# Gated scan: filler products of TensorE laid out anew, the multiply by 1 - z ahead of x, the far product behind xr

**Profile.** One profiled execution on the slowest core, in us unless ns is written; L12 is line 12 of the kernel. 1 busy time (PEld: TensorE's weight loads), 2 busy tenths in 40 slices (PEclk: granted clock), 3 DMA queues, 4 the chain that ended last, 5 costly groups with the idle time before them and its releaser, 6 DMA issues. The chain is left out here.

```text
span 1436.0 us, 25346 instructions
## 1 busy us (share of the span) xinstructions
PE 1137.8 (79%) x7716; PEld 804.0 (56%) x7716; DVE 934.5 (65%) x2891; ACT 530.7 (37%) x1234; POOL 540.8 (38%) x785
## 2 busy tenths in 40 slices
PE   8999999999999986999846662247866875875783
PEld 5655656656566643999735552144644654654562
DVE  3676867767676862144457875807776776776776
ACT  3444444444444440131214443852232222322221
POOL 2333334333343330011125666505534533551653
PEclk9999999999999995565667775565555556555555
DMA  4010101101010002100010000572433523354221
GB/s 131 1 64 1 63 16 47 47 17 63 0 63 0 20 0 64 25 0 0 0 70 30 29 0 0 146 282 49 116 71 102 133 64 115 86 105 122 56 57 45
DMA packets 53059, 82.56 MB, mean 57 GB/s; under 512 B 14902, under 2 KB 27590, under 8 KB 52454
## 3 DMA queue, kind: packets, MB, share of 16 engines
q1 hardware_dynamic: 50374, 80.43, 20.0%
q10 hardware_dynamic: 2592, 0.97, 0.3%
HBM read 58.24 MB, written 8.81 MB: 47 GB/s over the span
## 5 line engine op out<-in xcount | busy, mean ns | idle before, releaser
L294 POOL TENSOR_TENSOR zh<-z,h 128x512 f32<-128x512 f32 x64 | 95.0, 1484 | 245.2 <-ACT z L237 245.2
L375 DVE SCALAR_TENSOR_TENSOR n_pre<-ps,b_hh,r 128x512 f32<-128x512 f32 x80 | 59.6, 745 | 83.9 <-ACT r L235 83.3
L1415 ACT ACTIVATE ps<-ps,bias 128x64 f32<-128x64 f32 x128 | 37.1, 290 | 204.4 <-PE ps L1618 204.4
L1618 PE MATMUL ps<-x_near,wh 128*32 128x64 f32 x2048 | 82.8, 311 | 26.4 <-DVE x_near L1501 23.7
L385 DVE TENSOR_TENSOR n<-n,z 128x512 f32<-128x512 f32 x80 | 70.4, 880 | 43.8 <-ACT n L247 43.1
L235 ACT ACTIVATE r<-ps,b_rz 128x512 f32<-128x512 f32 x80 | 55.0, 687 | 118.5 <-PE ps L504 118.5
L1618 PE MATMUL ps<-xr,wh 128*32 128x64 f32 x1024 | 56.0, 312 | 53.8 <-DVE xr L1545 53.6
L1470 POOL TENSOR_TENSOR sums<-sums,far 128x256 f32<-128x256 f32 (+7 forms) x116 | 87.8, 757 | 18.7 <-DVE sums L1561 18.7
L1454 POOL TENSOR_TENSOR x_near<-x_near,coefs 128x64 f32<-128x64 f32 x124 | 39.6, 320 | 135.4 <-DVE x_near L1535 72.1
L1606 PE MATMUL ps<-x_fm,wx 128*128 x256 | 77.4, 448 | 13.6 <-issue 8.8
L237 ACT ACTIVATE z<-ps,b_rz 128x512 f32<-128x512 f32 x80 | 55.0, 687 | 82.3 <-PE ps L508 82.3
(11 more groups left out here) (216 smaller groups left out, 2869.8 us busy)
## 6 DMA issues: line engine op xcount, KB each, us to landing
coefs<-near_coefs SPq DMA_DIRECT2D x16, 320.0 KB, 7.1
coefs<-near_coefs SPq DMA_DIRECT2D x16, 288.0 KB, 7.4
h_in<-in_x_fm SPq DMA_DIRECT2D x16, 256.0 KB
x_rows<-in_x_nm SPq DMA_DIRECT2D x16, 256.0 KB
adj<-in_adj_nm SPq DMA_DIRECT2D x16, 256.0 KB, 8.9
X<-in_x_nm SPq DMA_DIRECT2D x8, 512.0 KB, 4.3
x_in<-X SPq DMA_DIRECT2D x16, 256.0 KB, 2.3
staged<-X SPq DMA_DIRECT2D x8, 512.0 KB, 3.0
```

The source lines that it names most:

```text
L294: nc.gpsimd.tensor_tensor(zh[:, s, :], z[:, s, :], src[:, s, :], ALU.mult).then_inc(zh_ready, 1)
L375: nc.vector.scalar_tensor_tensor(out=n_pre[:, s, :], in0=ps[:, HN[s], :], scalar=b_hh[:, 2:3], in1=r[:, s, :], op0=ALU.add, op1=ALU.mult). ...
L1618: one = nc.tensor.matmul(ps[rows, bank, column], wh[:, which, rows], moving, start=False, stop=True, skip_group_check=True)
```

**Starting point.**

| what | value |
|---|---|
| median time | 1433.83 us |
| the profiled execution's own time | 1437.91 us |
| its span in the trace | 1436.0 us |
| mean granted TensorE clock, as a share of full speed | 0.732 |
| busy: PE, DVE, ACT, POOL | 79%, 65%, 37%, 38% |
| xr (L1545) in the scan: instructions, first and last start | 128, 973.3 and 1417.0 us |
| the third span, mean time from x to x (L1501): first block, second block | 2.77 us, 3.02 us |
| the far product (L1514): 9 rows, 2 rows | 0.76 us, 0.29 us |
| from the start of one operation of VectorE to the next, where the second waits for nothing | 0.13 us |
| from the start of late (L1499) to the start of x (L1501) | 0.27 us |
| from the start of xr to the start of late, where late waits for hc | 1.17 to 1.19 us |

**Reference program.**

```python
def step(h, i):
    x = jnp.take(h_e, i, axis=1)
    row = jnp.take(norm_adjT, i, axis=1)
    x_par = jnp.einsum('bj,bjd->bd', row, h)
    iou = x @ W_ioux.T + b_ioux + x_par @ W_iouh.T + b_iouh
    r, z = jnp.split(iou, 2, axis=1)
    r, z = (jax.nn.sigmoid(r), jax.nn.sigmoid(z))
    hc = jnp.tanh(x @ W_coux.T + b_coux + x_par * r @ W_couh.T + b_couh)
    h_new = z * x_par + (1.0 - z) * hc
    h = jax.lax.dynamic_update_slice(h, h_new[:, None, :], (0, i, 0))
    return (h, None)
h_out, _ = jax.lax.scan(step, h_e, jnp.arange(n))
```

**Patch.** In `after_tanh`, the multiply by 1 - z (`fresh`) moves from behind x_par(n + 1) to between `late` and x_par(n + 1). The far product leaves `after_tanh` for a function of its own, `reach_far`, which is called behind the next node's xr. On TensorE the fillers get new places: "ahead" ones stand between the z gate and the candidate's product, "behind" ones after the candidate's product. `tanh_of_x` moves from behind the candidate of odd nodes, where it waited for hc, to ahead of the candidate of even nodes, whose columns it opens.

```diff
@@ -1497,20 +1497,25 @@
                 if n + 1 < SPAN:
                     dve.wait_ge(near_z_ready, step)
                     nc.vector.tensor_tensor(late, near_z, hc[:, n % 2], ALU.mult).then_inc(late_ready, 1)
+                nc.vector.scalar_tensor_tensor(out=fresh[:], in0=gate_column(Z, n), scalar=1.0, in1=hc[:, n % 2],
+                                               op0=ALU.subtract, op1=ALU.mult, reverse0=True).then_inc(fresh_ready, 1)
+                if n + 1 < SPAN:
                     dve.wait_ge(late_ready, step)
                     nc.vector.tensor_tensor(x_par(n + 1), early[:], late, ALU.add).then_inc(x_ready, 1)
-                nc.vector.scalar_tensor_tensor(out=fresh[:], in0=gate_column(Z, n), scalar=1.0, in1=hc[:, n % 2],
-                                               op0=ALU.subtract, op1=ALU.mult, reverse0=True).then_inc(fresh_ready, 1)
                 if s == 0:
                     dve.wait_ge(h_turned, span * BLOCKS + p + 1)
                 dve.wait_ge(zx_ready, turn)
                 dve.wait_ge(fresh_ready, turn)
                 nc.vector.tensor_tensor(h_new[:, p % 2, s], fresh[:], zx, ALU.add).then_inc(h_ready, 1)
+
+            def reach_far(span, n):
+
+                p, s = divmod(n, S)
                 if FARS[n] > 0:
                     if n > 1:
 
                         dve.wait_ge(far_added, span * REST_NODES + n - 1)
-                    dve.wait_ge(h_ready, turn)
+                    dve.wait_ge(h_ready, span * SPAN + n + 1)
                     nc.vector.tensor_tensor(far[:, n % 2, 0:FARS[n]], coef(n, 1, FARS[n]),
                                             h_new[:, p % 2, s].unsqueeze(1).broadcast_to([P, FARS[n], B]),
                                             ALU.mult).then_inc(far_ready, 1)
@@ -1543,6 +1548,8 @@
                     dve.wait_ge(r_ready, turn)
                     dve.wait_ge(x_ready, turn)
                     nc.vector.tensor_tensor(xr[:], x_par(n), gate_column(R, n), ALU.mult).then_inc(xr_ready, 1)
+                    if n:
+                        reach_far(span, n - 1)
                     dve.wait_ge(z_ready, turn)
                     if n + 1 < SPAN:
                         dve.wait_ge(near_x_ready, step)
@@ -1639,9 +1646,10 @@
                                               h_new[:, p % 2].rearrange("p n (b g) -> p g n b", g=NG)[:, g], identity[:])
                 one.then_inc(h_turned, 1)
 
-            gate_slots = {2: (0,), 3: (1,), 4: (2,), 5: (3,), 6: (4, 5), 7: (6, 7)}
-            spread_slots = {1: {3: (0,), 4: (1,), 5: (2,), 6: (3,)},
-                            2: {3: (0, 1), 4: (2, 3), 5: (4, 5), 6: (6, 7)}}
+            gates_ahead = {7: (5,)}
+            gates_behind = {2: (0, 1, 2), 6: (3, 4), 7: (6, 7)}
+            spreads_ahead = {1: {3: (0,), 5: (3,)}, 2: {3: (0,), 5: (5,)}}
+            spreads_behind = {1: {3: (1,), 4: (2,)}, 2: {3: (1, 2), 4: (3, 4), 5: (6, 7)}}
 
             with pe.Fori(0, P // SPAN) as span:
                 for chunk in range(8):
@@ -1684,13 +1692,22 @@
                         pe.wait_ge(fresh_ready, turn - 1)
                     gate(1, Z[p % 2], column, x_par(n)).then_inc(z_done, 1)
                     nearest = BLOCK_PAIRS.index((p - 1, p)) if p else None
+                    distant = [(pair, g) for pair, (k, target) in enumerate(BLOCK_PAIRS) if target == p + 1 and k < p
+                               for g in range(NG)]
+                    if n and s % 2 == 0:
+                        tanh_of_x(block, s)
                     if p and s == 1:
                         if p > 1:
                             pe.wait_ge(corr_added, corrections_before(span, p, s))
                         pe.wait_ge(h_nm_ready, 2 * block - 1)
                         spread(span, nearest, 0, REACH - S)
-                    if p and s == 2:
-                        spread(span, nearest, 3, REACH - S)
+                    if s == 3 and p in spreads_ahead:
+                        pe.wait_ge(corr_added, corrections_before(span, p, s))
+                    for at in spreads_ahead.get(p, {}).get(s, ()):
+                        spread(span, *distant[at], 0)
+                    if p + 1 < BLOCKS:
+                        for chunk in gates_ahead.get(s, ()):
+                            gates_of_x(block + 1, chunk, (R[(p + 1) % 2], Z[(p + 1) % 2]))
                     pe.wait_ge(xr_ready, turn)
                     gate(2, C, slice(n % 2 * B, (n % 2 + 1) * B), xr[:]).then_inc(c_done, 1)
                     if p and s == 0:
@@ -1703,19 +1720,12 @@
                         spread(span, nearest, 1, REACH - S)
                         pe.wait_ge(h_nm_ready, 2 * block)
                         spread(span, nearest, 2, REACH - S)
-                    distant = [(pair, g) for pair, (k, target) in enumerate(BLOCK_PAIRS) if target == p + 1 and k < p
-                               for g in range(NG)]
-                    if s == 3 and p in spread_slots:
-                        pe.wait_ge(corr_added, corrections_before(span, p, s))
-                    for at in spread_slots.get(p, {}).get(s, ()):
-                        pair, g = distant[at]
-                        spread(span, pair, g, 0)
+                        spread(span, nearest, 3, REACH - S)
+                    for at in spreads_behind.get(p, {}).get(s, ()):
+                        spread(span, *distant[at], 0)
                     if p + 1 < BLOCKS:
-                        for chunk in gate_slots.get(s, ()):
+                        for chunk in gates_behind.get(s, ()):
                             gates_of_x(block + 1, chunk, (R[(p + 1) % 2], Z[(p + 1) % 2]))
-                    if s % 2 and n + 1 < SPAN:
-                        pe.wait_ge(hc_ready, turn)
-                        tanh_of_x(block, s + 1)
                 turn_block(span, BLOCKS - 1)
```

**After the run.** New time over old: 1.0142, so slower.

The changed kernel took 1454.29 us, the median of 4 runs (1452.56 to 1456.18), beside 1434.18 us for the kernel before (1432.98 to 1434.64, 4 runs). The ratio is 1.0142, with a 95% interval of 1.0123 to 1.016: about 20 us slower. The profiled execution took 1452.56 us.

A forecast was written before the change was run, and what follows sets the result against it. It took a dependent chain from x to the next x, no engine being full, to bound each of 128 scan steps. A net 2 to 3 us more per span, 8 to 12 over four, gave 1444 us, range 1430 to 1456.

The forecast's parts named there:

- a step would cost 2.5 us plus the far product: Scan steps: with the far product behind xr, its route becomes the longer one in nearly all steps having one.
- The part from xr to x: Scan step: issue, far product, GpSimd's add, early, late, then x; 1.34 us plus the product.
- the part from x to xr: Scan step: the stretch from x to xr, put at about 1.2 us.
- its term for the fourth block of each span: Fourth block of each span: slightly better, with fewer far rows; no separate size given.
- the first was put at 0.26 us more per step: First block: a step costs on average 3.03 us against 2.77 before.
- the second at 0.13: Second block: corrections wait for the same sum and come on top; about 3.15 us against 3.02.
- The third was said to be level: Third block of each span: should be level, no gain or loss.
- the chain through GpSimd's add: Behind xr: early needs the far product's first row, added first by GpSimd; 0.08 us to GpSimd and 0.32 there.
- The multiply by 1 - z ahead of x: VectorE, ahead of x: fills a gap between two dependent operations, worth almost nothing.
- The filler delays: TensorE, every second step: tanh_of_x ahead of the gates delays them roughly 0.3 us; over 64 steps, 19 us.

**Why the prediction had the direction right and half the size.**

**The main cause.** The far product (0.22 to 0.76 us of VectorE, in 120 of 128 steps) was taken from a place where most of its length lay beside the chain, ahead of xr while TensorE and ScalarE made the gate r, and put into a place where all of it is on the chain, between xr and the next x. Over the scan's steps the way from x to xr became 38.2 us shorter (177.2 to 139.0), the way from xr to the next x 55.9 us longer (187.8 to 243.7). With nothing but this move the kernel before went to 1454.38 us (ratio 1.013, interval 1.0097 to 1.0162), the whole change to 1454.29 us (1.0142). With this move alone taken out of the change, the kernel took 1415.94 us (0.9855).

**What the prediction had right.** It said that a step would cost 2.5 us plus the far product, by way of GpSimd's add and early. In steps that nothing else lengthens, the trace gives 2.46 us plus the far product: 3.03 us with six rows (0.57), 2.89 us with four (0.43), 3.23 us with nine (0.76). VectorE waited for GpSimd's add in all 120 steps with a far product (ahead of early in 100, ahead of a correction in 20), in the kernel before in none. The part from xr to x was put at 1.34 us plus the product and came to 1.37; the part from x to xr was put at 1.2 us and came to 1.10 in nearly all steps.

**What was mis-sized.** The forecast was 1444 us, 8 to 12 us more; in the traces the steps alone cost 17.7 us more (4.42 us in each of four spans). The step of the prediction that failed is its term for the fourth block of each span, which was said to become slightly better because it has fewer far rows. It became 1.46 us slower per span, 5.8 us in all. Among the rows and times on record before the forecast there is none of that block. In the kernel before it already had the shortest steps of all, 2.75 us on average (19.28 / 7), probably because it has the fewest fillers, a reason that no run tested. By the prediction's own rule, 2.5 us plus a far product that takes 0.38 us on average there, its steps had to become longer. On top, its one step with a correction grew from 2.92 to 3.58 us. The other blocks came near, in part by luck: the first was put at 0.26 us more per step and lost 0.20, the second at 0.13 and lost 0.19, and these two misses cancel. In the second most of the loss fell on the two steps with a correction (3.12 to 3.79 us and 3.06 to 3.30). The third was said to be level and was (25.70 to 25.54 us).

**What GpSimd has to do with it.** The prediction followed the chain through GpSimd's add and left it there. A kernel in which GpSimd got its row before xr, the other rows staying behind xr, took 1430.51 us (0.9956): early never waited, but from xr to x a step with nine rows still took 1.94 us, against 2.13 with the whole product behind xr and 1.47 with the whole product ahead. So two routes carry the far product into the chain, the add on another engine and VectorE's own order. The first was only 0.1 to 0.2 us longer in most steps, 0.47 us in those with a correction; taking the wait away uncovers the other. Of the 38.7 us by which the steps with the product behind xr exceeded those with it ahead, the early row took back 23.2; how much of the rest is the additional operation and the clock was not separated.

**The small parts.** The multiply by 1 - z ahead of x was judged worth almost nothing. Alone in the kernel before it gave 1426.73 us (0.9924), with 6.7 us less in the steps of the trace. It lets h_new, and so the far product ahead of xr, start 0.3 us sooner, and xr is then held less. The prediction looked only at the gap that the multiply fills and not at what stood behind it in VectorE's order. The filler delays were priced at 19 us. The late starts of the gates add up to 31.2 us in the trace of the kernel before, to 0.5 in that of the changed one; the new filler order alone gave 1423.28 us (0.9893), 14 us less, a part of it perhaps by the higher clock. These two gains vanish once the far product sets the step: with it alone behind xr and with all three parts together the times are the same.

**What stays open.** Of the 20 us between the medians the traces place 18: 17.7 in the steps and 0.4 between the spans. The changed kernel's runs fell near 1452.6 and near 1456 us, and in the traces the work ahead of the scan, which the change leaves as it was, differs by as much (first xr at 969.87 us here, at 973.28 in the kernel before). That the other 2 us lie there is likely but not shown.

**What to carry to other kernels.**

Before an operation is moved out of the way of one wait, write down what waits for its result and what stands behind it in its engine's order at the new place, each with its length: here the product held xr by a few tenths where it was, and the next x by its full length where it went. A short operation is worth more than its gap when a long one stands behind it in the same queue. And read rows from each kind of block before adding a sum over blocks: the one not read gave a third of the loss.

**What was not expected of the hardware.**

The granted clock followed the order of work. In the scan's steps of the kernel before and of the changed one TensorE had a mean of 0.50 to 0.52 of full speed, nearly all the time the lower of its two levels (1.2 and 2.4 GHz). With the new filler order and the far product ahead of xr it had 0.57 to 0.62. Two stretches of that kernel's fourth span, in the view of busy time by stretch (from and to; us, then busy us and count of PE, PEld, DVE, ACT, POOL, then the granted clock, DMA share, GB/s):

```profile
1353.00:1360.00 7.00, 7.00 (x74) 5.29 (x73) 5.43 (x23) 1.78 (x7) 4.57 (x8) 0.50 0.84 94
1360.00:1372.00 12.00, 9.26 (x149) 6.54 (x142) 9.64 (x45) 3.87 (x15) 8.53 (x19) 0.93 0.35 113
```

TensorE was busy without a gap for these 7 us (and for 16.48 of the 16.5 us up to 1360), then most of the next 12 us were granted at the higher level, in which the products of the r and z gates took 0.43 us in place of 0.65. That kernel had 30 of its 128 steps so, the changed one 3. In its third span the rise came behind a stretch of 5.5 us without a gap (1208.5 to 1214 us). But such a stretch alone does not account for it: the changed kernel has one of 8 us in its fourth span, and the 12 us behind it stayed at the lower level:

```profile
1354.00:1362.00 8.00, 8.00 (x86) 5.58 (x90) 5.37 (x27) 2.20 (x9) 3.74 (x10) 0.50 0.01 3
1362.00:1374.00 12.00, 10.69 (x119) 7.64 (x112) 7.76 (x31) 3.52 (x14) 6.14 (x13) 0.50 0.77 156
```

What in the two orders of work makes this difference was not found. Its size calls for care all the same: two orders have to be compared over stretches at one level. In 11 steps of the fourth span, all at the lower level, this kernel took 32.5 us, the kernel before 33.2 and the changed one 35.4. The Trainium skill, "TensorE: Matmul & The Clock Gate", section "What's actually happening", has the same two levels; the trace agrees, with 0.50 of full speed from 1353 to 1360 us and 1.00 from 1364 to 1370 us.
